# Down and output products placed anew among the steps of a fused attention and feed-forward block

### Which function is being tuned?

```python
xn = _layernorm(x)                        # x: 2 x 512 x 512, float32
q = xn @ wq.T + bq                        # 32 heads of 16; one key and one value head
scores = einsum('bqhd,bkd->bhqk', q, k1) / sqrt(16)
weights = softmax(where(causal, scores, -inf))
attn = einsum('bhqk,bkd->bqhd', weights, v1)
# oct_ternary_linear: weights rounded to -s, 0, s and expanded by the octonion product
h = silu(oct_ternary_linear(xn, w_gate)) * oct_ternary_linear(xn, w_up)     # 1,360 wide
out = x + (attn @ wo.T + bo) + oct_ternary_linear(h, w_down)
```

### What does the change do?

Each down chunk gets a place in the tables `EVEN_AT` and `ODD_AT`, by tile parity, as (step within three, place). The first step's visits move to places 2, 4 and 7. The output products move to other places. VectorE adds a finished even tile before the last two maxima, not behind them. ScalarE makes the high half of the last hidden block after the first two exponentials, not before them. One wait before the fifth tile's output product is dropped.

```diff
-VISIT_AT = {0: 0, 3: 1, 6: 2}
+VISIT_AT = [{2: 0, 4: 1, 7: 2}] + [{0: 0, 3: 1, 6: 2}] * (NG - 1)
...
-DOWN_EVEN = [{4: (0, 1), 5: (1, 2), 6: (2, 3), 8: (3, 4), 9: (4, 5)},
-             {1: (5, 6), 2: (6, 7), 4: (7, 8), 5: (8, 9), 6: (9, 10), 7: (10, MF)}]
-DOWN_ODD = [{0: (0, 1), 1: (1, 2), 2: (2, 3), 4: (3, 4), 5: (4, 5), 6: (5, 6), 8: (6, 7), 9: (7, 8)},
-            {0: (8, 9), 1: (9, 10), 2: (10, MF)}]
+EVEN_AT = [(0, 4), (0, 5), (0, 7), (0, 8), (0, 9), (1, 0), (1, 1), (1, 2), (1, 4), (1, 5), (1, 5)]
+ODD_AT = [(1, 7), (1, 8), (1, 9), (2, 1), (2, 2), (2, 4), (2, 5), (2, 7), (2, 8), (2, 9), (3, 1)]
+DOWN_AT = {}
+for j in range(NT // 2):
+    for odd, places in enumerate((EVEN_AT, ODD_AT)):
+        for m, (step, s) in enumerate(places):
+            DOWN_AT.setdefault((3 * j + step, s), []).append((2 * j + odd, m))
...
-OUT_AT = {k: [(s, k - DOWN_STEPS, c) for c, s in enumerate((4, 6, 8)) if k - DOWN_STEPS < TT]
+OUT_AT = {k: [(s, k - DOWN_STEPS, c) for c, s in enumerate((4, 7, 9) if k < NG - 2 else (4, 6, 8)) if k - DOWN_STEPS < TT]
              + [(1, k - DOWN_STEPS - 1, DC - 1) for _ in range(k > DOWN_STEPS)] for k in range(DOWN_STEPS, NG + 1)}
-LATE_AT = {NG - 2: [(4, 4, 0), (5, 4, 1), (6, 5, 0), (7, 5, 1), (8, 6, 0), (9, 6, 1)],
-           NG - 1: [(0, 7, 0), (2, 7, 1)],
+LATE_AT = {NG - 2: [(2, 4, 0), (5, 5, 0), (7, 6, 0), (9, 7, 0)],
+           NG - 1: [(0, 4, 1), (2, 5, 1), (5, 6, 1), (7, 7, 1)],
            NG: [(0, 4, 2), (2, 5, 2), (4, 6, 2), (5, 7, 2)]}
...
-                    hidden_high(m, b, rows)
+                    if B * m + b < B * MF - 1:
+                        hidden_high(m, b, rows)
...
                 for s in range(NBLK):
                     exponent(k, s)
+                    if k == 0 and s == 1:
+                        hidden_high(MF - 1, B - 1, FL)
...
                 if k:
                     turn_sums(k - 1)
+                if down_added and down_added[1]:
+                    add_down(down_added[0])
                 if rows:
                     maxima(k + EARLY, 3)
                     maxima(k + EARLY, 4)
-                if down_added and down_added[1]:
-                    add_down(down_added[0])
...
                     elif t == TT:
                         pe.wait_ge(rows_used, NU * NG)
-                        pe.wait_ge(mt_read, NG)
...
-                    j, phase = k // 3, k % 3
-                    if j < NT // 2 and phase < 2 and s in DOWN_EVEN[phase]:
-                        down(2 * j, *DOWN_EVEN[phase][s])
-                    if j < NT // 2 and phase == 2 and s in DOWN_ODD[0]:
-                        down(2 * j + 1, *DOWN_ODD[0][s])
-                    if 0 < j <= NT // 2 and phase == 0 and s in DOWN_ODD[1]:
-                        down(2 * j - 1, *DOWN_ODD[1][s])
+                    for tile, m in DOWN_AT.get((k, s), []):
+                        down(tile, m, m + 1)
```

More of the change, by code:

```diff
@@ L1023, in _ @@
                         scores_by_column(k, s)
-                    if k + EARLY < NG and s in VISIT_AT:
-                        for n in VISITS[VISIT_AT[s]]:
+                    if k + EARLY < NG and s in VISIT_AT[k]:
+                        for n in VISITS[VISIT_AT[k][s]]:
                             scores_by_row(k + EARLY, n)
```

### Where does the old version spend its time?

How to read it: one execution, slowest core, us unless ns; L and a number is a source line. 1 busy time by engine, 2 the same in 40 slices (tenths; PEclk the granted TensorE clock), 3 DMA queues, 4 the chain that set the end, 5 groups by cost and what they waited for, 6 DMA issues and landing times.

```text
span 322.6 us, 8397 instructions
## 1 busy us (share of the span) xinstructions
PE 309.2 (96%) x3535; PEld 142.3 (44%) x3535; DVE 207.1 (64%) x399; ACT 162.7 (50%) x291; POOL 100.7 (31%) x139
## 2 busy tenths in 40 slices
PE   7899999999999999899999999999999999989995
PEld 2544444345444444444444454444444444434441
DVE  4897994774456656677686767776776768740224
ACT  1529937775533333674457455644564564453420
POOL 4110004678444444332223222322231233222210
PEclk9999999999999999999999999999999999999999
DMA  7960112662000000011121021101111110100003
GB/s 253 381 224 25 43 49 83 170 188 68 0 2 0 3 2 2 2 36 26 49 53 44 12 55 53 34 22 53 51 27 30 53 51 4 38 3 34 35 35 130
DMA packets 19110, 19.52 MB, mean 61 GB/s; under 512 B 5632, under 2 KB 15488, under 8 KB 19072
## 3 DMA queue, kind: packets, MB, share of 16 engines
q1 hardware_dynamic: 18240, 18.42, 18.3%
q10 hardware_dynamic: 832, 0.56, 0.5%
HBM read 13.46 MB, written 5.51 MB: 59 GB/s over the span
## 4 chain that ended last, share of the span: by engine, by line
PE 79%; DVE 9%; ACT 6%; issue 4%; DMA 1%; POOL 0%; POOLq 0%; SPq 0%; DVEq 0%
PE ps L882 18%; PE ps L912 12%; PE ps L969 12%; PE ps L980 10%; PE ps L943 9%; PE ps L997 7%; PE ps L936 4%; PE ps L818 3%; DVE xhl L568 1%; DMA x_sb<-x 1%; DVE hid L681 1%; DVE early L603 1%; ACT early L532 1%; DVE mgu L611 1%; DVE gated L675 1%
## 5 line engine op out<-in xcount | busy, mean ns | idle before, releaser
L708 DVE TENSOR_REDUCE negm<-ps 128x2 f32<-128x512 f32 (+7 forms) x128 | 89.1, 743 | 19.5 <-PE ps L943 19.5
L882 PE MATMUL ps<-xhl,mgu 128*128 128x512 f16 (+1 forms) x352 | 78.4, 380 | 1.7 <-DVE hid L681 1.7
L532 ACT ACTIVATE early<-ps 128x512 f32<-128x512 f32 x80 | 46.5, 596 | 41.7 <-PE ps L969 39.9
L532 ACT ACTIVATE mgu<-ps 128x512 f32<-128x512 f32 x80 | 46.5, 596 | 40.6 <-PE ps L969 38.8
L969 PE MATMUL ps<-raw,kstack 98*128 98x512 bf16 x160 | 58.5, 382 | 2.9 <-ACT mgu L532 1.0
L912 PE MATMUL ps<-mdT,hbuf 128*128 128x512 f16 (+1 forms) x176 | 52.7, 380 | 0.0
L882 PEld LDWEIGHTS ps<-xhl,mgu 128*128 128x128 f16 (+1 forms) x352 | 34.0, 99 | 41.6 <-DVE hid L681 3.0
L943 PE MATMUL ps<-kstack,raw 96*32 96x224 bf16 (+15 forms) x1024 | 40.7, 277 | 0.0
L368 POOL TENSOR_SCALAR_AFFINE_SELECT early<-early 128x512 f32<-128x512 f32 x32 | 20.3, 634 | 63.1 <-ACT early L532 63.0
L368 POOL TENSOR_SCALAR_AFFINE_SELECT mgu<-mgu 128x512 f32<-128x512 f32 x32 | 20.3, 635 | 62.1 <-ACT mgu L532 61.9
L348 POOL TENSOR_TENSOR hbuf<-hid,hbuf 128x512 f16<-128x512 f32 (+1 forms) x22 | 26.2, 1191 | 36.9 <-ACT hbuf L488 36.9
(11 more groups left out here) (94 smaller groups left out, 285.4 us busy)
## 6 DMA issues: line engine op xcount, KB each, us to landing
raw<-q_parts SPq DMA_DIRECT2D x96, 64.0 KB, 2.3
q_parts<-hbuf SPq DMA_DIRECT2D x8, 256.0 KB, 2.3
out<-x_sb SPq DMA_DIRECT2D x8, 256.0 KB, 2.1
early<-wqT SPq DMA_DIRECT2D x1, 1024.0 KB, 7.8
x_sb<-x SPq DMA_DIRECT2D x2, 512.0 KB, 11.7
wo_sb<-woT SPq DMA_DIRECT2D x1, 1024.0 KB, 15.2
q_parts<-hbuf SPq DMA_DIRECT2D x8, 128.0 KB, 1.7
raw<-wg SPq DMA_DIRECT2D x1, 680.0 KB, 9.2
```

What stands on the lines that cost most here:

```text
L532: nc.scalar.activation(dst, ps[:, 4 + s % 2, :].rearrange("p (h q) -> p h q", h=GH), ACT.Exp, scale=float(HD) ** -0.5).then_inc(exp_ready, 1)
L708: last = nc.vector.tensor_reduce(negm[:, g % 2, 2 * a:2 * a + 2], ps[:, bank:bank + 2, col:col + keys], axis=AX.X, op=ALU.max, negate=True)
L882: last = nc.tensor.matmul(ps[0:rows, bank, :], w[:, c, m * P:m * P + rows], xh[:, c, t], start=c == 0 and h == 0, stop=c == DC - 1 and h == 1)
```

### How long did it take before?

| | |
|---|---|
| time, median of 3 (range) | 324.74 us (324.38 to 325.04) |
| profiled execution | 324.42 us, span 322.6 us |
| TensorE products busy | 309.2 us (96%) |
| VectorE busy | 207.1 us (64%) |
| ScalarE busy | 162.7 us (50%) |
| granted TensorE clock | 0.999 |
| column scores (L969) | 160 |
| exponentials (L532) | 160, 596 ns each |
| down products (L912) | 176, 380 ns each |
| output products (L997) | 64 records, 598 ns each |

### What was predicted before the run?

TensorE, busy for 96% of the span, was taken to bound the sixteen attention steps, leaving only its waits for ScalarE to win. Terms: 2.8 + 1.5 - 1.2 + 0.9 + 0.2 = 4.2 us; forecast 320.5 us, range 319.3 to 322.4.

### Did it help?

The edit saved 1.4% of the run time.

The kernel takes 319.63 us (median of five runs, 319.45 to 322.52) where the kernel before took 324.74 (also five runs): 5.1 us less. Over all runs the ratio is 0.9862, 95% interval 0.9843 to 0.9881. One run, of 322.52 us, had a lower granted clock (0.989 on the mean, the other four 1.0); the ratio counts it, the medians (0.984 of the time before) hardly do. The profiled executions differ by 4.8 us (324.42 and 319.63; spans 322.6 and 317.8).

A forecast was written before the change was run, and what follows sets the result against it.

The forecast's parts named there:

- The pairs of bare places: End of every third step (4, 7, ...): filling two places without down product or row scores gains 4 x 0.71 = 2.8 us.
- The single bare places: Place 7 in the other steps: filling a gap of 0.19 us in each of eight gains 1.5 us.
- The new bare place 2: Steps 3, 6, 9 and 12: place 3's visit also waits for VectorE's first maxima; estimated loss 0.3 us each, 1.2 in all.
- The down products' sum: Attention steps: gains of 2.8 and 1.5 us from filled places, less 1.2 us for places newly left bare.
- The end: Where output products go: waits of 0.34 and 0.56 us for ScalarE removed, 0.9 us, and about 0.2 in the last step.
- The first step: First attention step: counted as even, since its exponentials start earlier but its visits come later.
- The way to a slower kernel: Four steps: VectorE's earlier addition holds up row scores, costing 6 us, about 326.5 us; chance of slower 0.06.

### Why was the prediction right, and where its terms were off?

The main cause of the 5.1 us (324.74 to 319.63) is that TensorE no longer waits for ScalarE's exponentials at bare places, those of a step's ten that have nothing but column scores: down products, most of which stood beside row scores, where the exponential was hidden anyway, now stand there. Shown twice: with the down products' new places and the addition they need alone, the kernel took 320.76 us beside 324.46 before; and when two of these places were made bare again in four steps, with the same work and the same order on VectorE, the kernel took 322.55 us, each of the four steps growing from 11.24 to 11.96 us. The second cause is the same move for the output products in the last steps: with them and the dropped wait added to the down products, and nothing else, the kernel went from 320.76 to 319.23 us.

- The pairs of bare places. The prediction took 4 x 0.71 = 2.8 us from one gap between two starts; the four steps in question grew by 0.72 us each when the gap was put back. Right.
- The single bare places. Eight of them at 0.19 us, 1.5 in all, were counted from one row. In the trace before the gap is 0.20 in each. Right, but only until the first step's visits moved as well: in the kernel after, place 6 of the first step is bare in place of 7.
- The new bare place 2 in steps 3, 6, 9 and 12 was put at 0.3 us, since the visit behind it (a place with row scores) would wait for VectorE as well. Each cost 0.20: two column products and the start of the visit are 0.74 us apart where 0.53 would do, and the visit did not wait for VectorE's maxima on top. The term was 0.8 us, not 1.2. The down products' sum, 2.9 + 1.6 - 0.8 = 3.7 us where the prediction had 3.1, is what they brought alone.
- The end was under-sized most. The prediction summed the idle times that the rows print, 0.34 and 0.56 us, and 0.2 for the last step: 1.1 us. Steps 12 and 13 gained 0.23 (10.78 to 10.55, against the kernel with the down products alone) and 0.22 (10.99 to 10.77), and step 14 to the end 1.23 to 1.24: 1.7 us in the traces. An idle time in a row begins when the product before it is over, 0.38 us after its start, though the next could start after 0.22. Two rows before, TensorE, of two column products each, around the start and at place 3 of step 14:

```profile
283.48 0.73 PE L969 MATMUL ps<-raw,kstack 98*128 98x512 bf16 x2
...
285.64 0.59 PE L969 MATMUL ps<-raw,kstack 98*128 98x512 bf16 x2
```

The first row ends at 284.21, so its second product, 0.38 us long, started at 283.83. The next column product starts at 284.55, 0.72 us later where 0.22 is enough: a gap of 0.50, printed as a wait of 0.34. The two at 285.64 and the turn (transpose) of the maxima at 286.80 are 1.16 us apart where the same three take 0.53 without a wait: a gap of 0.6, printed as 0.56. That leaves 0.1 us for the last steps, where 0.2 was predicted. The prediction had used distances for the down products and printed waits here; and it had left out two gaps of about 0.1 us in each of steps 12 and 13.
- The first step was counted as even. It costs 0.4 us: with its visits and the last high half put back, the first step took 9.26 us instead of 9.70 (the kernel 319.23 us). In sum the early exponentials saved no wait: TensorE reaches place 4 about 0.9 us sooner only because 1.0 us of row scores, the visit of place 3, now comes behind it, and the waits printed in the step are 1.64 us where they are 1.20 with the old order.
- The way to a slower kernel, the addition holding up the row scores, did not come: in the kernel after, the addition (0.75 us) starts at 150.28, while VectorE waits for row scores, and the maxima behind it begin 0.71 us after their row scores (150.39 and 151.10), as they do in a step without an addition. Put behind the maxima again, the addition made the odd tile's first product wait about 2.2 us in each of four steps and the kernel took 331.89 us (329.1 in the run with a mean clock of 0.999). The earlier addition is no gain by itself but what the new places need.

So the mechanism that the prediction names is the one that the runs show, and the time, 0.9 us below the 320.5 predicted, lies near the low end of the range of 319.3 to 322.4. Of the 0.9, the traces, which differ by 4.8 us where the sum was 4.2, hold 0.6: the end brought 0.6 more, the new bare places cost 0.4 less and the filled ones brought 0.2 more; against that the first step lost 0.4, and the part ahead of the steps ended 0.2 later (132.20 and 132.37), which the change did not cause, since its first products were already that late (9.01 and 9.17). The remainder of 0.3 is the difference between the medians' 5.1 us and the traces' 4.8. That the first step's loss, left out of the sum, offsets part of the under-sized gains is luck.

### What carries over to other kernels?

On an engine that runs its program in order, work that is ready should stand where the engine would wait, not where other work already covers the wait: the same products in other places were worth 3.7 us here. Measure such gaps by the distance between starts against the distance where nothing waits, and look for a gap that repeats: 0.72 us in every third step does not show in a busy share of 96%. The Trainium skill (Perfetto Trace Analysis, Optimization Strategy) says that a gap which repeats on the engine that should be saturated can mean too little on-chip memory for the next tile. Here, by the program, the column scores have two banks, and a place waits until the exponential of two places earlier has read one; other work in the gap closed it, and another bank was not tried. Before a product is moved, follow the buffer that it writes: the tile's addition had to move with it.

### What did the runs show of the hardware?

TensorE's granted clock fell to half of its full 2.4 GHz within the attention steps, where no single wait was longer than 2.2 us. In the kernel with the addition behind the maxima this happened three times in the profiled execution: in the first step, and close to the end of the wait of 2.17 us in steps 1 and 4. In steps 7 and 10, with waits as long, the clock stayed full. The view by windows: the stretch and its length, the busy time (and count) of TensorE's products, its weight loads, VectorE, ScalarE and GpSimd, the granted clock as a share of full, the DMA share and GB/s: the first step up to place 4, what came then, and the same around the wait of 2.17 us in step 1.

```profile
132.60:136.40 3.80, 2.15 (x39) 0.88 (x37) 1.96 (x4) 3.10 (x7) 1.53 (x2) 1.00 0.00 0
136.50:139.80 3.30, 3.30 (x68) 1.70 (x68) 1.93 (x3) 0.60 (x1) 0.74 (x2) 0.50 0.05 7
...
153.30:155.50 2.20, 0.15 (x1) 0.00 (x0) 2.20 (x4) 0.60 (x1) 0.63 (x1) 1.00 0.00 0
156.90:160.20 3.30, 3.30 (x39) 1.23 (x38) 0.75 (x2) 1.60 (x4) 1.27 (x2) 0.50 0.32 91
```

In the first step no printed wait was longer than 0.8 us, TensorE was busy for 2.15 of 3.80 us, and the clock fell to 1.2 GHz; the step took 11.21 us. In the kernel after, the same stretch has the same busy time, the clock stayed full and the step took 9.70 us:

```profile
132.40:136.20 3.80, 2.15 (x39) 0.88 (x37) 1.96 (x4) 3.10 (x7) 1.53 (x2) 1.00 0.02 4
136.20:139.50 3.30, 3.26 (x84) 1.59 (x87) 2.35 (x4) 1.65 (x3) 0.85 (x2) 1.00 0.03 5
```

So the same work can meet either clock. Whether the first step's waits are also behind the one run of 322.52 us of the kernel after (mean clock 0.989) is not shown, since that run has no trace; one such fall in the first step (1.5 us) would be about half of its 2.9 us. The 18 timed runs beside the experiments of kernels with the old first step (ten of before, four with the down products alone, four with the first step put back) had mean clocks of 0.998 or more.
